# Mixing each token with its predecessor: vector passes or a second accumulated matmul

**Profiler page.** One profiled execution on the slowest core, in us unless ns is written; L12 is line 12 of the kernel. 1 busy time (PEld: TensorE's weight loads), 2 busy tenths in 40 slices (PEclk: granted clock), 3 DMA queues, 4 the chain that ended last, 5 costly groups with the idle time before them and its releaser, 6 DMA issues.

```text
span 447.4 us, 7379 instructions
## 1 busy us (share of the span) xinstructions
PE 406.0 (91%) x2197; PEld 130.3 (29%) x2237; DVE 356.7 (80%) x420; ACT 298.5 (67%) x584; POOL 50.6 (11%) x106
## 2 busy tenths in 40 slices
PE   4088999999999999999969999999999999999854
PEld 3011222222222232322212222222222232445423
DVE  5399888888888888888856888888888888797766
ACT  5400577777777777777747777777777777666671
POOL 9900010001000100000000100010001000012321
PEclk9999999999999999999998999999999999999986
DMA  5536300021002100110012000300000000000020
GB/s 147 149 91 216 98 11 3 0 72 37 3 0 67 42 2 1 54 55 1 1 48 66 1 2 3 105 3 0 3 0 3 1 1 2 0 3 1 1 70 25
DMA packets 10997, 15.57 MB, mean 35 GB/s; under 512 B 2448, under 2 KB 8464, under 8 KB 10384
## 3 DMA queue, kind: packets, MB, share of 16 engines
q1 hardware_dynamic: 10960, 15.08, 11.4%
HBM read 10.68 MB, written 4.19 MB: 33 GB/s over the span
## 4 chain that ended last, share of the span: by engine, by line
PE 83%; DVE 7%; issue 3%; DMA 2%; ACT 2%; SPq 2%; POOL 0%; POOLq 0%; ACTq 0%; DVEq 0%
PE ring_ps L432 27%; PE ring_ps L421 25%; PE max_ps L403 25%; DVE neg_max L789 2%; PE max_ps L451 1%; ACT probs L718 1%; DMA q_stack<-q_parts 1%; DMA columns<-in_L_ffn_mu_k_dram 1%; PE max_ps L475 1%; PE max_ps L483 1%; PE ring_ps L411 1%; DMA q_stack<-max_turned 1%; SPq L281 0%; PE ring_ps L475 0%; DVE qk_parts L876 0%
## 5 line engine op out<-in xcount | busy, mean ns | idle before, releaser
L789 DVE TENSOR_REDUCE neg_max<-max_ps 128x1 f32<-128x1024 f32 x256 | 301.6, 1219 | 69.2 <-PE max_ps L403 69.2
L718 ACT ACTIVATE probs<-ring_ps 128x512 f32<-128x512 f32 x512 | 267.9, 604 | 89.1 <-PE ring_ps L421 79.7
L403 PE MATMUL max_ps<-k_stack,q_stack 125*128 125x512 bf16 x512 | 163.6, 403 | 15.5 <-DMA q_stack<-q_parts 11.9
L421 PE MATMUL ring_ps<-q_stack,k_stack 128*128 128x512 bf16 x472 | 148.1, 384 | 6.9 <-issue 4.8
L432 PE MATMUL ring_ps<-probs,v_aug 128*32 128x512 f32 x1024 | 137.0, 607 | 0.1
L421 PEld LDWEIGHTS ring_ps<-q_stack,k_stack 128*128 128x128 bf16 x512 | 40.3, 97 | 149.9 <-ACT probs L718 124.9
L403 PEld LDWEIGHTS max_ps<-k_stack,q_stack 125*128 125x128 bf16 x512 | 49.1, 100 | 71.4 <-DVE neg_max L789 21.1
L1013 POOL TENSOR_TENSOR max_parts<-neg_max,no_max 128x16 bf16<-128x16 f32 x16 | 3.5, 220 | 345.1 <-DVE neg_max L789 345.1
L432 PEld LDWEIGHTS ring_ps<-probs,v_aug 128*32 128x32 f32 x1024 | 20.2, 108 | 52.5 <-ACT probs L718 45.2
L664 ACT ACTIVATE max_turned<-ring_ps 48x128 bf16<-48x128 bf16 x16 | 4.3, 270 | 37.2 <-PE ring_ps L411 37.2
L1055 POOL TENSOR_TENSOR rstd<-var_eps,minus_half 128x4 f32<-128x4 f32 (+1 forms) x10 | 9.0, 899 | 37.3 <-DVE var_eps L846 37.3
(11 more groups left out here) (72 smaller groups left out, 123.5 us busy)
## 6 DMA issues: line engine op xcount, KB each, us to landing
k_stack<-k_parts SPq DMA_DIRECT2D x24, 192.0 KB
q_stack<-q_parts SPq DMA_DIRECT2D x48, 96.0 KB
q_parts<-qk_parts SPq DMA_DIRECT2D x10, 128.0 KB, 3.4
k_parts<-qk_parts SPq DMA_DIRECT2D x5, 256.0 KB, 3.2
x_sb<-in_L_attn_inputs_dram SPq DMA_DIRECT2D x4, 256.0 KB, 3.6
out_dram<-o_sb SPq DMA_DIRECT2D x3, 256.0 KB, 2.2
q_stack<-max_turned SPq DMA_DIRECT2D x16, 12.0 KB
out_dram<-o_sb SPq DMA_DIRECT2D x2, 128.0 KB, 1.8
```

The costliest lines, as they stand in the source:

```text
L403: mm = nc.tensor.matmul(max_ps[:, e % 2, half, :], q_stack[0:MAX_ROW, buf, tile // HS2, h, tile % HS2 * P:(tile % HS2 + 1) * P], k_stack[0 ...
L421: nc.tensor.matmul(ring_ps[:, slot(fill_rank(0, u, last)), :], k_stack[:, j % BUF, h, tile * P:(tile + 1) * P], q_stack[:, j % BUF, half, ...
L718: nc.scalar.activation(probs[:, s % 2, h, :], ring_ps[:, slot(fill_rank(0, u, last)), :], ACT.Exp, scale=SCALE).then_inc(ring_drained, 1)
L789: nc.vector.tensor_reduce(neg_max[:, tile // (NT // 2), column:column + 1], max_ps[:, e % 2, :, :].rearrange("p k t -> p (k t)"), AX.X, AL ...
```

**Old kernel.**

| what | before |
|---|---|
| median of 3 runs | 447.06 us (446.32 to 450.38) |
| profiled execution, span | 447.4 us |
| PE busy | 406.0 us (91%) |
| DVE busy | 356.7 us (80%) |
| ACT busy | 298.5 us (67%) |
| POOL busy | 50.6 us (11%) |
| chain that ended last | PE 83%, DVE 7% |

**Reference program.**

```python
x = layernorm(x + attention(x, rotation, entangle))
x_prev = concatenate([zeros((B, 1, C)), x[:, :-1, :]], axis=1)
xr = mu_r * x + (1.0 - mu_r) * x_prev
xk = mu_k * x + (1.0 - mu_k) * x_prev
r = sigmoid(einsum('btc,dc->btd', xr, W_r))
k_act = square(relu(einsum('btc,dc->btd', xk, W_k)))
out = layernorm(x + r * einsum('btc,dc->btd', k_act, W_v))
```

**Modification.** The mixed inputs are no longer computed. `W_r` and `W_k` are scaled once, at the start, by mu (places 0 and 1 of `w_T`) and by 1 - mu (places 3 and 4). Each product is then two matmuls that accumulate in the same bank: the tokens against the first, the tokens one earlier (`h_T` read one column further left) against the second. TensorE waits for the copy of h in place of the mixing.

```diff
--- before.py
+++ after.py
@@ -108,7 +108,7 @@
         x_sb = sb("x_sb", [P, B * NT, C], F32)
         ident = sb("ident", [P, P], F32)
         ident_bf = sb("ident_bf", [P, P], BF16)
-        columns = sb("columns", [P, 4], F32)
+        columns = sb("columns", [P, 6], F32)
         qk_rest = sb("qk_rest", [P, 2 * B, T], F32)
         qk_parts = sb("qk_parts", [P, 2 * B, PARTS, T], BF16)
 
@@ -136,7 +136,7 @@
         minus_half = sb("minus_half", [P, TC], F32)
         neg_mean_rstd = sb("neg_mean_rstd", [P, B * NT], F32)
         w_sb = sb("w_sb", [P, 3, C], F32)
-        w_T = sb("w_T", [P, 3, C], F32)
+        w_T = sb("w_T", [P, 5, C], F32)
         h_T = sb("h_T", [P, B, 1 + T], F32)
         gate = sb("gate", [P, B * NT, C], F32)
         o_sb = sb("o_sb", [P, B * NT, C], F32)
@@ -145,9 +145,6 @@
         k_act = qk_rest[:, B:2 * B, :].rearrange("p b t -> p (b t)")
 
 
-        parts_memory = qk_parts[:, :, :, :].rearrange("p i a t -> p (i a t)").bitcast(F32)
-        change = parts_memory[:, 0:B * T]
-        mixed = parts_memory[:, B * T:3 * B * T].rearrange("p (i t) -> p i t", i=2)
 
         ring_ps = psum("ring_ps", [P, RING + 1, BANK], F32)
         max_ps = psum("max_ps", [P, 2, 2, BANK], F32)
@@ -212,8 +209,7 @@
         h_ready = sem("h_ready")
         h_turned = sem("h_turned")
         h_copied = sem("h_copied")
-        k_mixed = sem("k_mixed")
-        r_mixed = sem("r_mixed")
+        mu_turned = sem("mu_turned")
         k_ready = sem("k_ready")
         r_ready = sem("r_ready")
         k_act_done = sem("k_act_done")
@@ -464,24 +460,32 @@
                     tr = nc.tensor.transpose(mix_bank(p, 0)[:, t * P:(t + 1) * P], h_sb[:, PIECES[p][0] + t, :], ident[:, :])
                 tr.then_inc(h_turned, 1)
 
+            def token_shift(p, t=0, count=None):
+
+                b, token = PIECES[p][0] // NT, (PIECES[p][0] % NT + t) * P
+                count = PIECES[p][1] * P if count is None else count
+                return h_T[:, b, 1 + token:1 + token + count], h_T[:, b, token:token + count]
+
             def mix_k(p):
 
-
-                pe.wait_ge(k_mixed, p + 1)
+                pe.wait_ge(h_copied, p + 1)
+                if p == 0:
+                    pe.wait_ge(tail_set, 2)
                 if 0 < p < 3:
 
                     pe.wait_ge(gated, p)
-                first = PIECES[p][0] * P
-                nc.tensor.matmul(mix_bank(p, 1), w_T[:, 1, :], mixed[:, 1, first:first + PIECES[p][1] * P],
-                                 start=True, stop=True).then_inc(k_ready, 1)
+                now, before = token_shift(p)
+                nc.tensor.matmul(mix_bank(p, 1), w_T[:, 1, :], now, start=True, stop=False)
+                nc.tensor.matmul(mix_bank(p, 1), w_T[:, 4, :], before, start=False, stop=True).then_inc(k_ready, 1)
 
             def mix_r(p, pair):
 
-                pe.wait_ge(r_mixed, p + 1)
+                pe.wait_ge(h_copied, p + 1)
                 for t in (2 * pair, 2 * pair + 1):
-                    token = (PIECES[p][0] + t) * P
-                    mm = nc.tensor.matmul(mix_bank(p, 0)[:, t * C:(t + 1) * C], mixed[:, 0, token:token + P], w_T[:, 0, :],
-                                          start=True, stop=True)
+                    now, before = token_shift(p, t, P)
+                    nc.tensor.matmul(mix_bank(p, 0)[:, t * C:(t + 1) * C], now, w_T[:, 0, :], start=True, stop=False)
+                    mm = nc.tensor.matmul(mix_bank(p, 0)[:, t * C:(t + 1) * C], before, w_T[:, 3, :],
+                                          start=False, stop=True)
                 mm.then_inc(r_ready, 1)
 
             def mix_out(p, pair):
@@ -585,7 +589,7 @@
 
             pe.wait_ge(first_parts, ROW1 + 2)
             pe.wait_ge(rests_taken, ROW1 + 2)
-            pe.wait_ge(w_scaled, 2)
+            pe.wait_ge(w_scaled, 5)
             pe.wait_ge(first_half_landed, 2 * PARTS * 16)
 
             for e in range(UNITS * LEAD):
@@ -654,8 +658,13 @@
             second_part(0, which, 4, half_of(half))
 
             act.wait_ge(w_turned, 1)
-            nc.scalar.activation(w_T[:, 0:2, :].rearrange("p i c -> p (i c)"), max_ps[:, 1, 1, 0:2 * P], ACT.Identity)\
-                .then_inc(w_scaled, 1)
+            act.wait_ge(mu_turned, 1)
+            act.wait_ge(columns_landed[1], 2 * 16)
+            for i in range(2):
+
+                for place, column in ((i, 2 + i), (3 + i, 4 + i)):
+                    nc.scalar.activation(w_T[:, place, :], max_ps[:, 1, 1, :][:, i * P:(i + 1) * P], ACT.Identity,
+                                         scale=columns[:, column:column + 1]).then_inc(w_scaled, 1)
             nc.scalar.activation(w_T[:, 2, :], max_ps[:, 1, 1, 2 * P:3 * P], ACT.Identity, scale=0.5).then_inc(w_scaled, 1)
             second_part(1, 1, ROW1 + 1)
             second_part(1, 0, ROW1 + 2)
@@ -748,6 +757,7 @@
             nc.vector.memset(k_stack[P // 2:P, 0, :, :], 1.0).then_inc(ones_set, 1)
             dve.wait_ge(columns_landed[0], 2 * 16)
             dve.wait_ge(columns_landed[1], 2 * 16)
+            nc.vector.tensor_scalar(columns[:, 4:6], columns[:, 2:4], -1.0, 1.0, ALU.mult, ALU.add).then_inc(mu_turned, 1)
 
             def take_rest(b, which, counted, tokens=slice(0, T)):
 
@@ -863,20 +873,6 @@
                     nc.vector.tensor_scalar(h_sb[:, t, :], y_sb[:, t, :], mean_var[:, 0, t, 0:1],
                                             rstd[:, 0, t:t + 1], ALU.subtract, ALU.mult).then_inc(h_ready, 1)
 
-            def mix_for(p, i):
-
-                b, token, first, count = PIECES[p][0] // NT, PIECES[p][0] % NT * P, PIECES[p][0] * P, PIECES[p][1] * P
-                before, now = h_T[:, b, token:token + count], h_T[:, b, 1 + token:1 + token + count]
-                if i == 1:
-                    dve.wait_ge(h_copied, p + 1)
-                    if p == 0:
-
-                        dve.wait_ge(tail_set, 2)
-                    link(nc.vector.tensor_tensor(change[:, first:first + count], now, before, ALU.subtract))
-                nc.vector.scalar_tensor_tensor(out=mixed[:, i, first:first + count], in0=change[:, first:first + count],
-                                               scalar=columns[:, 2 + i:3 + i], in1=before, op0=ALU.mult, op1=ALU.add)\
-                    .then_inc((r_mixed, k_mixed)[i], 1)
-
             def square_k(p):
 
                 first = PIECES[p][0] * P
@@ -928,24 +924,18 @@
             scale_attention(3)
             norm_h(0)
             add_x(2, 3)
-            mix_for(0, 1)
-            mix_for(0, 0)
             average(0, 1)
             square_k(0)
             norm_h(1)
             apply_gate(0)
             scale_attention(4)
             add_x(4)
-            mix_for(1, 1)
-            mix_for(1, 0)
             scale_attention(5)
             add_x(5)
             average(0, 2)
             square_k(1)
             norm_h(2)
             apply_gate(1)
-            mix_for(2, 1)
-            mix_for(2, 0)
             z_stats(0)
             square_k(2)
             z_stats(1)
@@ -961,11 +951,7 @@
             z_bias(2)
             norm_h(3)
             norm_h(4)
-            mix_for(3, 1)
-            mix_for(4, 1)
-            mix_for(3, 0)
             square_k(3)
-            mix_for(4, 0)
             square_k(4)
             apply_gate(3)
             z_stats(3)
```

**Estimate beforehand.** TensorE, busy 22.72 of 24 us beside the last group, was taken as the limit. Net 3.45 there, 0.5 in the tail and 0.1 at the start summed to 4.05 us: 451.0 us, range 448.6 to 453.2.

**After the run.** The edit cost 0.8% of the run time.

| | before | after |
|---|---|---|
| median of 20 runs | 448.08 us (446.32 to 450.38) | 451.89 us (448.06 to 454.73) |
| profiled execution, span | 447.4 us | 451.3 us |
| PE busy | 406.0 us | 415.7 us |
| DVE busy | 356.7 us | 348.2 us |
| ACT busy | 298.5 us | 299.2 us |

The ratio is 1.008, 95% interval 1.0054 to 1.0106: slower, by 3.8 us by the medians and 3.9 us by the spans.

A forecast was written before the change was run, and what follows sets the result against it.

The forecast's parts named there:

- The price of the second products: Beside the last group, TensorE: 0.85 us for k plus 0.90 for r per large piece, 5.25 us for three.
- What returns: Beside the last group: about 1.3 us of k's waits for vector mixing, perhaps 0.5 more of TensorE's 1.28 us idle.
- VectorE's time: Beside the last group: VectorE, busy 18.71 of 24 us, had room; three vector passes per piece leave it.
- The tail: Two last pieces of 256: k starts 0.85 us earlier, takes 1.7 more; r costs 0.4 to 0.85; taken as +0.5.
- The start: Chain at the kernel's start: only the small column operation touches it, estimated 0.1 us; ScalarE's extra scalings lie behind loads.
- a gain: Beside the last group: faster needs the freed vector passes to have been the limit; faster by over 1%, chance 0.03.
- The slower side: No idle returns beside last group, tail stays at 1.2 GHz, adding 1.7 us: 454.1 us; slower by over 1%, chance 0.40.

**Why the prediction was right, and which of its terms were off.**

The forecast was 0.9% slower, a sum of 4.05 us that gave 451.0; measured were 451.89 us and a ratio of 1.008 (1.0054 to 1.0106), 3.8 us between the medians. The forecast started from 447.06 us, the median of three runs; twenty gave 448.08. Below, two stretches of one trace are compared with the same of another: the one beside the last attention group, where three pieces of 512 tokens go through the mixing layer, and the tail behind it, with two pieces of 256.

**The main cause.** The change doubles the k and r products on TensorE, which was busy for 22.72 of 24 us beside the last attention group, and gives back only its waits for the vector mixing. Doubling the products of the kernel before, with the vector mixing kept, lengthened that stretch by 5.16 us; the whole change lengthened it by 3.31. So 5.16 us were paid and 1.85 returned. With the tail's 0.48 us this is 3.79 of the 3.87 us by which the last normalisation started later in the trace.

**The price of the second products** was forecast as 0.85 us for k and four times 0.22 for r in each of three pieces, 5.25 us in all. They took 0.86 and 0.22, and 5.16 us in all. About half of it was r's: with r mixed by VectorE again and multiplied once, the stretch was 2.68 us shorter, and both stretches together were 0.63 us over the kernel before where the full change was 3.79 over it. That r could go back free is an order in time: in that kernel r's two vector passes ended at 399.64 us, while k's two products ran from 399.08 to about 400.8.

**What returns** was forecast as 1.3 us, the two waits of 0.45 and 0.85 us in front of k's products, and perhaps 0.5 us of other idle time. The sum, 1.8, was close to the 1.85 measured, but the split was not, and that they met is partly luck. The 0.5 was taken out of the 1.28 us for which TensorE stood idle between 400 and 424 us, but 0.85 of those are the third piece's wait itself, already counted; 0.43 were left, and none of it is seen to return. Between the kernel before with its products doubled and the changed one, whose matmuls cost the same here, the first piece is 0.72 us shorter, the second 0.00, and the third 1.12. What was missing in the forecast sat in the same two waits: each was 0.27 us larger than its row said. The first one can be followed:

```profile
397.55 0.60 PE L421 MATMUL ring_ps<-q_stack,k_stack 128*128 128x512 bf16 x2
398.61 1.12 PE L475 MATMUL max_ps<-qk_parts,w_T 128*128 128x512 f32 x2 [0.45 <-DVE qk_parts L876]
399.57 0.38 PE L421 MATMUL ring_ps<-q_stack,k_stack 128*128 128x512 bf16 x1
```

These are rows of the kernel before. The bracket counts idle time from the end of the scores, 397.55 + 0.60 = 398.15. But without a wait k's product begins 0.44 us after the scores' start, as it did after the change (397.63 to 398.07), not 0.60: TensorE lets the next matmul in before the last has drained. From start to start the wait cost 1.06 - 0.44 = 0.62 us. And this product took 0.96 us to the next start, 0.10 more than the 0.86 after the change, 0.72 in all. (In the second piece, where k's product follows a weighing and waited in neither kernel, it took 0.96 us before and 0.97 after, so a wait is not the only thing that goes with the 0.10.) The Trainium skill, page "TensorE: Matmul & The Clock Gate", section "Part 2: What happens when you issue a matmul", says that the drain of one matmul overlaps the fill of the next; these rows agree. The Trainium skill, page "Perfetto Trace Analysis", section "Summary: the profiler window per engine type", calls the end of a TensorE row an estimated one, which is in keeping with the 0.16 us by which the bracket falls short here.

**VectorE's time** was taken as worth nothing beyond that wait, since it was busy for 18.71 of 24 us. That held: with the vector passes put back into the changed kernel and read by nobody, the stretch beside the last group took 35.32 us, the same as without them.

**The tail** was forecast as +0.5 us and measured as +0.48. The forecast took 0.85 off for an earlier start of k's products, added 1.7 for doubling them and 0.4 to 0.85 for r's, and then came down to 0.5 for a clock that might rise sooner, an amount that it did not work out. After the transposes k's products started 1.16 us later instead of 2.14: 0.98 us gained, where 0.85 were forecast. The two k products, doubled, took 3.57 instead of 1.87 us, all of them at 1.2 GHz (granted clock 0.50). From the first r product to the gating it took 1.69 us (442.13 to 443.82) instead of 1.94 (438.02 to 439.96), although r's products were doubled: all but the first ran at 2.4 GHz or nearly so. Before, the clock rose in the window from 439.65 to 440.15, after r's and the output product of the first small piece had run mostly at half; after, it rose between 442.06 and 442.56, with the first r products. Windows of TensorE, before and then after:

```profile
438.15:438.65 0.50, 0.50 (x4) 0.50 0.16 33
439.15:439.65 0.50, 0.50 (x4) 0.50 0.00 0
439.65:440.15 0.50, 0.50 (x6) 0.88 0.00 0
```

```profile
441.56:442.06 0.50, 0.50 (x2) 0.50 0.00 0
442.06:442.56 0.50, 0.50 (x4) 0.71 0.00 0
442.56:443.06 0.50, 0.50 (x7) 1.00 0.00 0
```

So -0.98 + 1.70 - 0.25 = +0.47. Counted from the transposes the clock rose about 1 us sooner than before (4.7 against 5.6 us), and the pause of 0.78 us ahead of k's product was gone, as the forecast had imagined; that the one brought the other is not shown. As the amount was a guess, the near match of 0.5 and 0.48 is in part luck.

**The start** was given 0.1 us for the small column operation. The vector pass behind it started 0.07 us after it, and by the first h transposes the changed kernel stood 0.08 us behind. That this is the operation's doing is not shown: the executions differ by more on the way. The first scores began 0.32 us later (21.60 against 21.28), and latest of all (22.11) in the kernel before with doubled products, which has no such operation; near 230 us the changed kernel was 0.09 us ahead, and then paused for 0.25 us longer.

**The rivals of the forecast**: a gain asked that VectorE be the limit, which the changed kernel with the vector passes put back and unread rules out (35.32 us either way). The changed kernel without its second products, which leaves out part of the result, shows all that there was to win from the missing mixing: 3.47 us over both stretches, 0.55 of it in the tail behind k's earlier start, in an execution whose clock was higher there. The second products cost more than that. The slower side, no wait returned and 1.7 us in the tail, is what the kernel before with doubled products did (5.16 and 1.68 us).

**What to carry to other kernels.**

Moving elementwise work into extra matmuls on a busy TensorE pays only where it waits longer for that work than the matmuls take: count the idle time ahead of the matmul that waited, and what the row leaves out, here 0.27 us for each wait. Move at most the part that somebody waits for: r's mixing was waited for by nobody, and moving it made up 3.2 of the 3.8 us. Here even k's part did not pay: its second products took three times 0.86 us, 2.58, its waits gave back 1.85, and with k alone moved the kernel was still 0.63 us longer. The wait itself was worth having back, though; a mixing done earlier, or in smaller passes ahead of k, might get part of it without more matmuls (that was not tried).

**What the runs showed of the hardware.**

TensorE pauses once in the middle of every profiled execution, at about 230 us, where its loop over the groups begins its second round; the profile names no releaser. The pause was 3.51 us in the kernel before, 2.32 in the one with both mixing and two products, whose work up to there is the same, and 3.59 to 3.92 in the four others. TensorE's timeline, before and then with two products:

```profile
229.65 1.07 PE L432 MATMUL ring_ps<-probs,v_aug 128*32 128x512 f32 x8
234.23 0.60 PE L421 MATMUL ring_ps<-q_stack,k_stack 128*128 128x512 bf16 x2 [3.51 <-issue]
...
237.08 1.69 PE L432 MATMUL ring_ps<-probs,v_aug 128*32 128x512 f32 x8
```

```profile
230.06 1.06 PE L432 MATMUL ring_ps<-probs,v_aug 128*32 128x512 f32 x8
233.45 0.60 PE L421 MATMUL ring_ps<-q_stack,k_stack 128*128 128x512 bf16 x2 [2.32 <-issue]
...
235.28 1.07 PE L432 MATMUL ring_ps<-probs,v_aug 128*32 128x512 f32 x8
```

Busy time from 231 to 245 us (the last three numbers are the granted clock, DMA share and GB/s), before and then with two products:

```profile
231.00:245.00 14.00, 10.71 (x50) 3.00 (x52) 7.41 (x7) 7.00 (x14) 0.00 (x0) 0.88 0.29 87
```

```profile
231.00:245.00 14.00, 11.62 (x68) 3.46 (x66) 9.70 (x9) 8.75 (x17) 0.00 (x0) 1.00 0.29 87
```

After the pause of 3.51 us the clock fell, and eight weighing matmuls took 1.69 us; after that of 2.32 it did not, and they took 1.07. From the weighing ahead of the pause to the first h transposes the first trace needs 166.10 us (229.65 to 395.75), the second 163.30 (230.06 to 393.36): 2.8 us, of which 1.2 are the pause; the rest lies behind it, and a lower clock for some us fits that. That is most of the size of the whole change, and it comes from a place that the change does not touch: a difference of whole executions would mix it in. The Trainium skill, page "Runtime: NRT & Kernel Launch", section "Instruction fetch mechanics", says that a taken branch to a target outside the fetched window stalls the engine for a fetch; the traces are in keeping with that. Their records of DMA packets on the instruction queue have two of 16 KB at the pause of the kernel before (229.89 to 230.99 and 230.29 to 232.52 us) and one at the shorter pause (230.55 to 231.75); the four other traces, with pauses of 3.59 to 3.92 us, have two as well. That the second packet makes the pause longer is a fit over six traces and was not tested. The queue's totals, before and then with two products (packets, MB, share):

```profile
q8 instruction: 23, 0.38, 0.4%
```

```profile
q8 instruction: 22, 0.36, 0.4%
```
